# Adding each tile's second expert result by an accumulating gather, on one core

## The chip, the cores and the metric

The kernel runs on one core of a Trainium2 chip. Its time is the device time of one execution in microseconds (us); three executions of the kernel before took 2675.5 to 2685.56 us, with a median of 2682.57. One execution was recorded by the hardware profiler, and all rows below come from it. The engines are called PE (TensorE, matrix products; PEld is its weight load), DVE (VectorE), ACT (ScalarE), POOL (GpSimd) and SP (SyncE, which here issues most of the DMAs).

## The reference

The input x has 2 x 512 tokens of 1024 numbers. Four blocks follow each other, each adding its result to x: a gated cross-attention with a state-like residual, a mixture of eight experts, a cross-attention with 32 heads, and a feed-forward block with emulated fp8 quantisation. The change lies between the second and the third:

```
def _L0_ffn_ref(x, W_gate, b_gate, W_e, b_e):
    logits = x @ W_gate + b_gate
    _, top_idx = jax.lax.top_k(logits, 2)
    y_all = jax.nn.relu(jnp.einsum('bsd,edh->bseh', x, W_e) + b_e)
    y = jnp.take_along_axis(y_all, top_idx[..., None], axis=2)
    return y.mean(axis=2)
...
x = x + jnp.tanh(g_ffn[0]) * _L0_ffn_ref(_layernorm(x, axis=-1), ...)
x = x + jnp.tanh(g_xattn[1]) * _L1_xattn_ref(_layernorm(x, axis=-1), ctx_1024, ctx_1024, 0, mask_SxS2_ff0)
```

Each token's two chosen expert results are averaged, multiplied by one gate, and added to x. Then x is normalised per token for the queries of the cross-attention.

## The kernel before

The 1024 tokens are 8 tiles of 128 (NT = 8), and X stays in on-chip memory (SBUF) as one [128, 8, 1024] f32 tensor. The program is a sequence of blocks; in each, every engine has its own instruction list, and the engines meet through semaphores. Their order is written out by hand. Each engine works through its list in order, so an instruction that waits holds back all that stands behind it on its engine.

In the expert block (function experts_and_cross_attention, L1442) each normalised token row is scattered to two slots in HBM, one for each of its experts. 23 slot tiles (NS) of 128 rows are multiplied by their expert's weights, and the results go to HBM as the tensor e_results (Ys). When all 23 are stored (L1611 to L1613), GpSimd issues 16 indirect gathers (L1616): for each tile t its first and its second expert result, row by row, into two tiles got[t][0] and got[t][1] of 128 x 1024 f32 (512 KB). Each adds 16 to the tile's semaphore s_got[t] when it has landed. After the twelfth gather (t == 5) GpSimd does first_rstd (L1110, L1112), a small reciprocal root for tile 0.

VectorE (L1831 to L1849) has meanwhile prepared the attention's keys. For each tile it waits for both gathers (s_got[t] at 32), adds half the gate times each result to X with one scalar_tensor_tensor each (L1836), and computes the tile's mean and variance: two bn_stats (L1840) and a bn_aggr (L1843). Each add raises s_add, which the attention knows as s_expert_added. After tile 3 VectorE calls first_queries (L1402), which scales and normalises the first query tile (L1404, L1336). ScalarE copies it into a stack (L1166), GpSimd adds the low parts (L1120, function stack), TensorE transposes the stack in four groups (L1252), and VectorE copies each group (L1359, function queries): one after each of the tiles 5, 6 and 7, and one at the end. Then the scores of the first head can start (L1266).

The attention's code stands in cross_attention (L1033), whose functions sync, first_rstd, gpsimd, scalar, tensor and vector are called at the end of the expert block's lists. SP loads the mask (L1093) once s_expert_added has reached 4, and two context tiles after it (L1097), because the mask lies where the first 16 KB of each partition's gather tiles were. ScalarE waits until s_expert_added shows that all adds are done (L1208), since its probabilities lie where other gather tiles were.

Of the kernel before, what the change touches and what calls it, by code (L numbers as in the profile page):

```python
# [14 lines left out]
F32, F32R, BF16 = mybir.dt.float32, mybir.dt.float32r, mybir.dt.bfloat16  # L15
I32, U32 = mybir.dt.int32, mybir.dt.uint32
ALU, ACT, AX = mybir.AluOpType, mybir.ActivationFunctionType, mybir.AxisListType

P = 128
B, S, D = 2, 512, 1024  # L20
TB = S // P
NT = B * TB
# [1010 lines left out]
def cross_attention(k):  # L1033

    nc, a, sem, bank, X = k.nc, k.a, k.sem, k.bank, k.X
# [101 lines left out]
    def scalar(act):  # L1137
        act.preload_act_table_set("exp_and_others")
        def keys(b):
            for t in range(KT1):  # L1140
                n = b * KT1 + t
                if n < KT1:
                    act.wait_ge(s_ctx0, 16 * KT1)
                else:
                    act.wait_ge(s_ctx[t % 2], 16 * (t // 2 + 1))
                if t == 0 and b:
                    act.wait_ge(s_pv, b * W // 2)
                if n >= 2:
                    act.wait_ge(s_kt, 2 * (n - 1))
                act.activation(V[:, t, :, 0, :], ctx_of(n)[:], ACT.Copy)  # L1150
                act.activation(ks[t % 2][:, :, 0:2, :], bc(ctx_of(n)[:], 2, 2), ACT.Copy).then_inc(s_kh, 1)
                if t >= 1:
                    copy(b, t - 1)
            copy(b, KT1 - 1)

        def copy(b, t):
            n = b * KT1 + t
            act.wait_ge(s_kt, 2 * n + 1)
            act.activation(kT[:, 0:4, t * P:t * P + P], bank[2 * (t % 2)].bitcast(F32R).rearrange("p (g q) -> p g q", q=P),
                           ACT.Copy).then_inc(s_kca, 1)  # L1160

        def queries(n):
            act.wait_ge(s_qn, n + 1)
            if n >= 1:
                act.wait_ge(s_S, use_q(n - 2, QG - 1) + 1)
            act.activation(qs[:, :, 0:4:2, :], bc(qn[:], 2, 2), ACT.Copy).then_inc(s_qh, 1)  # L1166

        def probs(w):
            n, h = place(w)
            act.wait_ge(s_m, use_s(n, h) + 1)  # L1170
            act.activation(Pb[:, w % NPB, :], Pb[:, w % NPB, :], ACT.Exp, scale=-1.0, bias=smin[:, n % 2, h:h + 1],  # L1171
                           accum_out=rsum[:, n % 2, h:h + 1]).then_inc(s_p, 1)

        def high_probs(w):
            n, h = place(w)
            j = w // 2 % 2
            if w % 2 == 0 and w >= 4:
                act.wait_ge(s_pv, w // 2 - 1)
            for half, turned, done in ((0, s_t4, s_h4), (1, s_t5, s_h5)):
                act.wait_ge(turned, w + 1)  # L1180
                act.activation(PTh[j][:, 4 * half:4 * half + 4, h % 2, :], bank[4 + half].rearrange("p (c q) -> p c q", q=P),  # L1181
                               ACT.Copy).then_inc(done, 1)

        def outputs(q):
            act.wait_ge(s_pv, q + 1)
            if q >= 2:
                act.wait_ge(s_ob, q - 1)
            act.activation(OT[q % 2][:], bank[6 + q % 2][0:2 * HD1, 0:2 * P], ACT.Copy).then_inc(s_ot, 1)

        def normed(q):  # L1190
            n, p = divmod(q, NP)
            half = p // (NP // 2)
            act.wait_ge(s_ob, q + 1)
            act.wait_ge(s_ri, q + 1)
            if p % (NP // 2) == 0 and n >= 1:
                act.wait_ge(s_add, 2 * n + half - 1)
            for e in range(2):
                h = 2 * p + e
                o = (h % NP) * HD1
                ins = act.activation(ov[:, half, o:o + HD1], bank[6 + q % 2][:, 2 * P + e * HD1:2 * P + (e + 1) * HD1], ACT.Copy,  # L1200
                                     scale=rinv[:, n % 2, h:h + 1])
            ins.then_inc(s_on, 1)

        for b in range(B):
            keys(b)
            if b == 0:
                queries(0)
                act.wait_ge(k.s_expert_added, 2 * NT)  # L1208
            for step in range(W + LAG + 7):
                w = b * W + step  # L1210
                q = step - LAG - 4
                if 0 <= q < W and q % 2 == 0:
                    outputs((b * W + q) // 2)
                q -= 1
                if 0 <= q < W and q % 2 == 0:
                    normed((b * W + q) // 2)
                if LAG <= step < W + LAG:
                    high_probs(w - LAG)
                if 1 <= step < W + 1:
                    probs(w - 1)  # L1220
                if step < W and w % NH1 == (4 if w < NH1 else 1) and w // NH1 + 1 < NT:
                    queries(w // NH1 + 1)
# [219 lines left out]
def experts_and_cross_attention(k):  # L1442
# [4 lines left out]
    nc, a, sem, bank, X = k.nc, k.a, k.sem, k.bank, k.X  # L1447
# [5 lines left out]
    Ys = nc.dram_tensor("e_results", (NS * P, D), F32).ap()  # L1453
# [43 lines left out]
    half = r.take("e_half", [P, 1], F32)  # L1497
# [3 lines left out]
    rh2 = k.Region(wring_at + (2 * RING + 6) * D * 4)  # L1501
    hrow += [rh2.take(f"e_h{t}", [P, D], F32) for t in range(4, NT)]
    rg = k.Region(wring_at)
    got = [[rg.take(f"e_got{t}_{i}", [P, D], F32) for i in range(2)] for t in range(NT)]
    HT0 = [k.Region(wring_at + 2 * RING * D * 4 * b).take(f"e_HT{b}", [P, KD, S], F32) for b in range(B)]

    s_wg, s_be, s_bz = sem("gate_loaded"), sem("expert_biases_loaded"), sem("expert_biases_cleared")
# [37 lines left out]
    with nc.Block() as block:  # L1545
# [43 lines left out]
        @block.gpsimd  # L1589
        def _(pool):  # L1590
            pool.memset(be[:], 0.0).then_inc(s_bz, 1)
            pool.memset(before[:], 1.0).then_inc(s_c, 1)
            pool.wait_ge(s_c, 1)
            pool.affine_select(out=before[:], in_=before[:], compare_op=ALU.is_ge, fill=0.0, base=-1,
                               pattern=[[1, E], [-1, E]], channel_multiplier=0).then_inc(s_c, 1)
            norm_gpsimd(pool)
            pool.memset(ones[:], 1.0).then_inc(s_c, 1)
            pool.memset(lower[:], 1.0).then_inc(s_c, 1)
            pool.wait_ge(s_c, 4)
            pool.affine_select(out=lower[:], in_=lower[:], compare_op=ALU.is_ge, fill=0.0, base=-1,  # L1600
                               pattern=[[1, P]], channel_multiplier=-1).then_inc(s_c, 1)
            pool.iota(step[:], pattern=[[1, NS]], base=0, channel_multiplier=0).then_inc(s_c, 1)
            pool.iota(pidi[:], pattern=[[0, 1]], base=0, channel_multiplier=1).then_inc(s_c, 1)

            pool.wait_ge(s_slot, 1)
            for t in range(NT):
                for i in range(2):
                    pool.indirect_dma_start(out=Hs, out_offset=bass.IndirectOffsetOnAxis(sloti[:, i, t:t + 1], 0),
                                            in_=hrow[t][:], in_offset=None).then_inc(s_fill, 16)

            for j in range(3):  # L1611
                pool.wait_ge(s_ys[j], 16 * ((NS - j + 2) // 3))
            pool.wait_ge(s_used, NS * NU)  # L1613
            for t in range(NT):
                for i in range(2):
                    pool.indirect_dma_start(out=got[t][i][:], out_offset=None, in_=Ys,  # L1616
                                            in_offset=bass.IndirectOffsetOnAxis(sloti[:, i, t:t + 1], 0)
                                            ).then_inc(s_got[t], 16)
                if t == 5:
                    nxt.first_rstd(pool)  # L1620
            nxt.gpsimd(pool)

# [112 lines left out]
        def _(dve):  # L1735
# [94 lines left out]
            dve.wait_ge(s_cd, 1)  # L1830
            for t in range(NT):  # L1831
                dve.wait_ge(s_got[t], 32)
                for i in range(2):
                    if i:
                        dve.wait_ge(s_add, 2 * t + 1)
                    dve.scalar_tensor_tensor(out=X[:, t], in0=got[t][i][:], scalar=half[:], in1=X[:, t],  # L1836
                                             op0=ALU.mult, op1=ALU.add).then_inc(s_add, 1)
                dve.wait_ge(s_add, 2 * t + 2)
                for i in range(2):
                    ins = dve.bn_stats(k.stats[:, t, 6 * i:6 * i + 6], X[:, t, i * 512:i * 512 + 512])  # L1840
                ins.then_inc(s_nst, 1)
                dve.wait_ge(s_nst, t + 1)
                ins = dve.bn_aggr(k.meanvar[:, t], k.stats[:, t])  # L1843
                if t in (0, NT - 1):
                    ins.then_inc(nxt.s_mv, 1)
                if t == 3:
                    first_queries()
                if t >= NT - 3:
                    queries(0, t - NT + 3)  # L1849
# [474 lines left out]
```

## Time and profile before

| | before |
|---|---|
| median of three executions | 2682.57 us (2675.5 to 2685.56) |
| profiled execution, its own time | 2684.42 us |
| its span, first to last instruction | 2682.7 us |
| PE busy | 2333.5 us, 87% |
| DVE busy | 2059.2 us, 77% |
| ACT busy | 1824.7 us, 68% |
| POOL busy | 238.3 us, 9% |
| DMA, mean over the span | 48 GB/s, 129.67 MB |
| 16 gathers of expert results, issued | 1020.7 to 1046.2 us |

Times in the rows are microseconds from the first instruction, unless marked ns. "L1836" is a line of the kernel. A busy share is an average over stages with different limits, so a change in one stage is judged by the rows of that stage, here about 1016 to 1077 us. A timeline row gives the start, the duration, the engine and line, the operation, what is written and read, and how many instructions are merged in it; the brackets at its end tell how long the engine stood idle before and what ended that.

### The profile page before, as it was taken

To read this page: it belongs to the slowest core of one execution; us is meant where nothing else is said; L and a number is where in the kernel's file an instruction comes from. 1 tells how busy PE (TensorE), PEld (TensorE's weight loads), DVE (VectorE), ACT (ScalarE), POOL (GpSimd) and SP (SyncE) were. 2 spreads that over 40 slices of the span, in tenths; PEclk is the share of its full clock that TensorE was granted. 3 is DMA by queue.
4 is the path that set the end of the run, shared out by engine and by line. 5 is a ranking of instruction groups with operands and counts; after the bars stand their busy time and mean duration, and the time that the engine had idled before them with its cause. 6 is when DMAs were issued, how large, how long until landed. Compare 5 with 4: busy or idle time off the path is not lost. (4 is left out here: it accounts for less than half of the span.)

```text
span 2682.7 us, 37731 instructions
## 1 busy us (share of the span) xinstructions
PE 2333.5 (87%) x12950; PEld 1850.9 (69%) x12950; DVE 2059.2 (77%) x3555; ACT 1824.7 (68%) x4187; POOL 238.3 (9%) x231
## 2 busy tenths in 40 slices
PE   6998889965399993899998999994299999999998
PEld 4665666643277773788887888884277778778777
DVE  4556666644388887899997999996987988989875
ACT  3566565642277772798887888896875766767754
POOL 1111111121200003010000101001300000000000
PEclk7689787767699995899998999997599999999999
DMA  8000000000665625000000000000000000000003
GB/s 317 1 1 1 1 1 1 1 0 2 233 223 182 222 105 200 1 1 1 1 1 36 9 9 9 1 9 24 12 24 17 24 21 20 21 20 24 21 9 126
DMA packets 33921, 129.67 MB, mean 48 GB/s; under 512 B 5466, under 2 KB 7539, under 8 KB 29060
## 3 DMA queue, kind: packets, MB, share of 16 engines
q1 hardware_dynamic: 29124, 110.49, 11.7%
q0 software_dynamic: 4608, 16.78, 1.6%
q8 instruction: 105, 1.72, 0.3%
q14 instruction: 84, 0.69, 0.1%
HBM read 161.33 MB, written 40.89 MB: 75 GB/s over the span
## 5 line engine op out<-in xcount | busy, mean ns | idle before, releaser
L1370 DVE CUSTOM_DVE_ANT_0 a_probs<-psum,mask 128x1024 f32<-128x1024 f32 x256 | 310.5, 1214 | 53.9 <-PE psum L1266 53.8
L1379 DVE TENSOR_TENSOR a_PT_lo<-psum,a_PT_hi 128x512 fp32r<-128x512 f32 x512 | 328.6, 683 | 14.1 <-ACT a_PT_hi L1181 14.0
L1181 ACT ACTIVATE a_PT_hi<-psum 128x512 fp32r<-128x512 f32 x512 | 277.1, 592 | 84.3 <-PE psum L1278 84.1
L1171 ACT ACTIVATE a_probs<-a_probs,a_smin 128x1024 f32<-128x1024 f32 x256 | 294.6, 1151 | 27.5 <-DVE a_smin L1370 27.5
L1278 PE MATMUL psum<-ident,a_probs 128*128 128x128 f32 x2048 | 277.6, 278 | 17.4 <-DVE a_PT_lo L1379 15.6
L1278 PEld LDWEIGHTS psum<-ident,a_probs 128*128 128x128 f32 x2048 | 234.0, 142 | 67.1 <-issue 32.4
L1295 PE MATMUL psum<-a_PT_hi,a_V 128*64 128x256 f32 x1024 | 278.2, 299 | 1.4 <-DVE a_PT_lo L1379 1.4
L1824 DVE TENSOR_TENSOR We_lo<-We_raw,We_hi 128x2048 fp32r<-128x2048 f32 x92 | 209.8, 2292 | 60.0 <-ACT We_hi L1658 59.9
L1295 PE MATMUL psum<-a_PT_lo,a_V 128*32 128x256 f32 x1024 | 236.3, 280 | 0.0
L1658 ACT ACTIVATE We_hi<-We_raw 128x2048 fp32r<-128x2048 f32 x92 | 176.2, 1918 | 78.4 <-PE psum L1727 56.2
L1979 ACT ACTIVATE f_v<-f_raw,f_inv 128x128 f32<-128x128 bf16 x512 | 156.1, 390 | 45.3 <-PE psum L2091 37.9
L1266 PE MATMUL psum<-a_kT,a_qT 128*128 128x512 f32 x512 | 178.3, 431 | 7.1 <-DVE a_qT L1359 5.0
L2139 PE MATMUL psum<-f_W1T_hi,f_DT_hi 128*128 128x512 f32 x448 | 180.5, 403 | 3.5 <-DVE f_DT_lo L2228 3.5
L2107 PE MATMUL psum<-f_W0T_hi,f_XT_hi 128*128 128x512 f32 x448 | 181.0, 404 | 0.0
L2107 PE MATMUL psum<-f_W0T_lo,f_XT_hi 128*128 128x512 f32 x448 | 175.4, 392 | 0.0
L2107 PE MATMUL psum<-f_W0T_hi,f_XT_lo 128*128 128x512 f32 x448 | 175.3, 391 | 0.0
L2139 PE MATMUL psum<-f_W1T_hi,f_DT_lo 128*128 128x512 f32 x448 | 175.1, 391 | 0.0
L2139 PE MATMUL psum<-f_W1T_lo,f_DT_hi 128*128 128x512 f32 x448 | 174.8, 390 | 0.0
L1986 ACT ACTIVATE f_v<-f_v,f_scale 128x128 f32<-128x128 f32 x512 | 156.2, 392 | 0.0
L2091 PE MATMUL psum<-ident,f_v 128*128 128x128 f32 x512 | 79.9, 307 | 86.5 <-ACT f_v L1986 86.5
L1725 PE MATMUL psum<-We_hi,e_HT_hi 128*128 128x512 f32 x368 | 149.0, 405 | 0.0
L1295 PEld LDWEIGHTS psum<-a_PT_hi,a_V 128*64 128x64 f32 x1024 | 138.7, 135 | 8.8 <-DVE a_PT_lo L1379 1.8
(300 smaller groups left out, 5269.1 us busy)
## 6 DMA issues: line engine op xcount, KB each, us to landing
We_raw<-in_we SPq DMA_DIRECT2D x92, 1024.0 KB
f_raw<-in_w SPq DMA_DIRECT2D x56, 256.0 KB, 2.6
e_hs<-e_slots SPq DMA_DIRECT2D x23, 512.0 KB, 3.4
e_results<-e_y SPq DMA_DIRECT2D x23, 512.0 KB, 2.6
X<-in_x SPq DMA_DIRECT2D x8, 512.0 KB, 8.2
out_x<-X SPq DMA_DIRECT2D x8, 512.0 KB, 2.6
f_x<-out_x SPq DMA_DIRECT2D x8, 512.0 KB, 6.6
out_x<-f_x SPq DMA_DIRECT2D x8, 512.0 KB
```

The source lines that it names most:

```text
L1171: act.activation(Pb[:, w % NPB, :], Pb[:, w % NPB, :], ACT.Exp, scale=-1.0, bias=smin[:, n % 2, h:h + 1], accum_out=rsum[:, n % 2, h:h + 1 ...
L1181: act.activation(PTh[j][:, 4 * half:4 * half + 4, h % 2, :], bank[4 + half].rearrange("p (c q) -> p c q", q=P), ACT.Copy).then_inc(done, 1)
L1266: ins = pe.matmul(bank[2 * (u % 2) + half], qT[n % 2][:, h, :], kT[:, h // REP, 512 * half:512 * half + 512], start=True, stop=True)
L1278: ins = pe.transpose(bank[4 + half][:, c * P:c * P + P], Pb[:, w % NPB, cols], k.ident[:])
L1295: ins = pe.matmul(dst, vals, pt[q % 2][:, c].rearrange("p e q -> p (e q)"), start=c == 0 and pt is PTh, stop=last and pt is PTh)
L1370: dve.tensor_tensor_reduce(Pb[:, w % NPB, :], sc, mask[:, n % TB], -1.0, 3e38, ALU.add, ALU.min, smin[:, n % 2, h:h + 1]).then_inc(s_m, 1)
L1379: dve.tensor_tensor(PTl[j][:, c, h % 2, :], bank[4 + half].rearrange("p (c q) -> p c q", q=P), PTh[j][:, c, h % 2, :].bitcast(F32), ALU.su ...
L1658: act.activation(Wh[(j * NU + u) % RING][:], raw[:, 2 * u:2 * u + 2, :], ACT.Copy).then_inc(s_whi, 1)
L1824: dve.tensor_tensor(Wl[g % RING][:], raw[:, 2 * u:2 * u + 2, :], Wh[g % RING][:].bitcast(F32), ALU.subtract).then_inc(s_wlo, 1)
L1986: ins = act.activation(v[i % 2][:, c, :], v[i % 2][:, c, :], ACT.Copy, scale=sc[:, i % 4, c:c + 1])
L2107: pe.matmul(bank[t % 4], x[:, t, kc, :], w[:, kc, :], start=i == 0, stop=False)
L2139: ins = pe.matmul(o, DT[t % 2][x][:, c, :], W1[w][:, c, cols], start=i == 0 and f > 0, stop=i == len(steps) - 1)
```

## The change

The second gather of a tile no longer goes to a tile of its own. It is issued with compute_op add, and so adds the second result to the first one in got[t] as it lands. It waits until the first gather of that tile has landed. GpSimd's order is: the first gathers of tiles 0 to 3; then, alternating, the second gather of tile t - 3 and the next first one; at the end the second gathers of tiles 5, 6 and 7. first_rstd stands after the second gather of tile 5, which is the fourteenth of the sixteen. VectorE adds once per tile. The waits that counted two adds per tile count one; SP's wait for 4 adds ahead of the mask is as it was, and the gather tiles are now half as many, so that 4 adds free the same bytes.

```
-                act.wait_ge(k.s_expert_added, 2 * NT)
+                act.wait_ge(k.s_expert_added, NT)
...
-    got = [[rg.take(f"e_got{t}_{i}", [P, D], F32) for i in range(2)] for t in range(NT)]
+    got = [rg.take(f"e_got{t}", [P, D], F32) for t in range(NT)]
...
-            for t in range(NT):
-                for i in range(2):
-                    pool.indirect_dma_start(out=got[t][i][:], out_offset=None, in_=Ys,
-                                            in_offset=bass.IndirectOffsetOnAxis(sloti[:, i, t:t + 1], 0)
+            def gather(t, i):
+                if i:
+                    pool.wait_ge(s_got[t], 16)
+                    pool.indirect_dma_start(out=got[t][:], out_offset=None, in_=Ys,
+                                            in_offset=bass.IndirectOffsetOnAxis(sloti[:, 1, t:t + 1], 0),
+                                            compute_op=ALU.add).then_inc(s_got[t], 16)
+                else:
+                    pool.indirect_dma_start(out=got[t][:], out_offset=None, in_=Ys,
+                                            in_offset=bass.IndirectOffsetOnAxis(sloti[:, 0, t:t + 1], 0)
                                             ).then_inc(s_got[t], 16)
-                if t == 5:
+
+
+            for t in range(NT + 3):
+                if t < NT:
+                    gather(t, 0)
+                if t >= 3:
+                    gather(t - 3, 1)
+                if t == 8:
                     nxt.first_rstd(pool)
...
                 dve.wait_ge(s_got[t], 32)
-                for i in range(2):
-                    if i:
-                        dve.wait_ge(s_add, 2 * t + 1)
-                    dve.scalar_tensor_tensor(out=X[:, t], in0=got[t][i][:], scalar=half[:], in1=X[:, t],
-                                             op0=ALU.mult, op1=ALU.add).then_inc(s_add, 1)
-                dve.wait_ge(s_add, 2 * t + 2)
+                dve.scalar_tensor_tensor(out=X[:, t], in0=got[t][:], scalar=half[:], in1=X[:, t],
+                                         op0=ALU.mult, op1=ALU.add).then_inc(s_add, 1)
+                dve.wait_ge(s_add, t + 1)
```

## Rows read from the trace of the kernel before

**Rows 1.** Busy time by engine (times instructions), granted clock, DMA share, rate, one window

```profile
1034.44:1074.95 40.51, 4.75 (x32) 4.22 (x32) 39.64 (x47) 1.91 (x1) 15.68 (x11) 0.50 0.43 167
```

The columns after the length are PE, PEld, DVE, ACT, POOL, PEclk, DMA share and GB/s.

**Rows 2.** Waits from 1016 to 1080: who, for whom, us in total, times, longest

```profile
PE psum L1252 <- POOL a_qs L1120: 24.8, 1, 24.8
...
PE psum L1266 <- DVE a_qT L1359: 5.0, 1, 5.0
```

**Rows 3.** Timelines of ScalarE and TensorE around the first queries and scores

```profile
1051.61 1.91 ACT L1166 ACTIVATE a_qs<-a_qn 128x2048 fp32r<-128x2048 f32 x1 [17.68 <-DVE a_qn L1336]
...
1075.01 2.08 PE L1266 MATMUL psum<-a_kT,a_qT 128*128 128x512 f32 x4 [5.04 <-DVE a_qT L1359]
```

**Rows 4.** Timeline of VectorE from its first add to its last query copies

```profile
1034.44 2.60 DVE L1836 SCALAR_TENSOR_TENSOR X<-e_got,e_half,X 128x1024 f32<-128x1024 f32 x2
1037.07 1.29 DVE L1840 BATCH_NORM_STATS2 stats<-X 128x6 f32<-128x512 f32 x2
1038.40 0.21 DVE L1843 BATCH_NORM_AGGREGATE meanvar<-stats 128x2 f32<-128x12 f32 x1
1038.52 2.55 DVE L1836 SCALAR_TENSOR_TENSOR X<-e_got,e_half,X 128x1024 f32<-128x1024 f32 x2
...
1050.76 0.81 DVE L1336 TENSOR_SCALAR a_qn<-X,meanvar,a_rq 128x1024 f32<-128x1024 f32 x1
...
1055.57 5.27 DVE L1836 SCALAR_TENSOR_TENSOR X<-e_got,e_half,X 128x1024 f32<-128x1024 f32 x2
...
1062.32 1.17 DVE L1359 CAST a_qT<-psum 128x1024 fp32r<-128x1024 f32 x1
1063.41 2.60 DVE L1836 SCALAR_TENSOR_TENSOR X<-e_got,e_half,X 128x1024 f32<-128x1024 f32 x2
...
1072.65 2.30 DVE L1359 CAST a_qT<-psum 128x1024 fp32r<-128x1024 f32 x2
```

**Rows 5.** All adds of expert results: ns min/median/max, first and last start

```profile
L1836 DVE SCALAR_TENSOR_TENSOR X<-e_got,e_half,X x16: 1230/1285/3952, 1034.4 to 1069.9; 128x1024 f32<-128x1024 f32 x16
```

**Rows 6.** Timeline of GpSimd: gathers, first_rstd, query stack

```profile
1020.70 1.10 POOL L1616 DMA_INDIRECT e_got<-e_results,e_sloti  x1 [313.84 <-DMA e_results<-e_y]
...
1024.60 0.94 POOL L1616 DMA_INDIRECT e_got<-e_results,e_sloti  x1 [0.31 <-issue]
1025.85 0.94 POOL L1616 DMA_INDIRECT e_got<-e_results,e_sloti  x1 [0.30 <-issue]
...
1038.70 1.14 POOL L1110 TENSOR_SCALAR vareps<-meanvar 128x1 f32<-128x1 f32 x1 [2.17 <-DVE meanvar L1843]
1039.92 1.59 POOL L1112 TENSOR_TENSOR rstd<-vareps,mhalf 128x1 f32<-128x1 f32 x1
1041.70 1.05 POOL L1616 DMA_INDIRECT e_got<-e_results,e_sloti  x1 [0.19 <-issue]
...
1053.60 4.84 POOL L1120 TENSOR_TENSOR a_qs<-a_qn,a_qs 128x2048 fp32r<-128x2048 f32 x1 [6.44 <-ACT a_qs L1166]
```

**Rows 7.** Landing of the gathers issued at 1020.70 and at 1024.60

```profile
DMA to landing us min/median/max: 4.6/4.6/4.6
...
DMA to landing us min/median/max: 6.2/6.2/6.2
```

**Rows 8.** A window while gathers run, columns as in Rows 1

```profile
1036.00:1038.00 2.00, 0.00 (x0) 0.00 (x0) 1.97 (x3) 0.00 (x0) 0.53 (x1) 0.50 1.03 416
```

**Rows 9.** The 16 scatters of normalised rows to HBM: ns to issue, landing

```profile
L1608 POOL DMA_INDIRECT e_slots<-e_h,e_sloti x16: 947/952/2363, 684.0 to 705.9; - x16
...
DMA to landing us min/median/max: 3.9/12.6/14.7
```

**Rows 10.** SP's issue of the mask, and its landing

```profile
1041.10 0.33 SPq L1093 DMA_DIRECT2D mask<-in_mask  x1
...
DMA to landing us min/median/max: 8.2/8.2/8.2
```

## The prediction

> **What bounds the kernel now.** The change touches one place: the handover from the experts to the cross-attention, where both expert results of each 128-token tile are gathered from HBM and added to X. So I read that place and not the averages of the page. First the window of it, from VectorE's first add to its last copy of queries [rows 1]: 40.51 us, of which VectorE is busy 39.64, while TensorE has 4.75 and ScalarE 1.91. VectorE sets this stretch alone. The waits say what hangs on it [rows 2]: TensorE waits 24.8 us for GpSimd's query stack and then for VectorE's query copies; its first scores start at 1075.01 [rows 3], 0.06 after VectorE's last copy ends (1072.65 + 2.30 = 1074.95 [rows 4]). Whatever VectorE finishes earlier here starts the attention earlier, and nothing after that point is tied to the clock. So the question is when VectorE ends its list, and I take 1074.95 as the mark.
>
> In VectorE's timeline [rows 4] the reader is to see one tile's work: two adds, 2.60 us together, two statistics of 1.29 together, an aggregate of 0.21; the next tile starts 4.08 after the last (1034.44 to 1038.52). None of these rows has idle time before it, so the gathers are ahead of VectorE now. After tile 3 come the scaled queries (1050.76), after tiles 5 to 7 the query copies (1062.32 and, two of them, 1072.65).
>
> **What is removed.** Eight of the sixteen adds [rows 5], 1.29 us each: 8 x 1.29 = 10.3 us at most. A tile then takes 4.08 - 1.29 = 2.79. One add in the rows is stretched: the pair at 1055.57 takes 5.27 instead of 2.57, the longest single one 3.95 [rows 4, 5]. It lies beside GpSimd's query stack, 1053.60 to 1058.44 [rows 6], and ends 1.08 after that (1055.57 + 3.95 = 1059.52). I keep this stall as the rows show it: an add that comes up while GpSimd stacks ends 1.08 us after the stack does.
>
> **What is added: a wait on GpSimd.** The second gather of a tile waits until the first has landed. Behind it in GpSimd's order stand the other gathers, the small first_rstd and the query stack. Today a gather takes 1.25 us of GpSimd with its gap (1024.60 to 1025.85 [rows 6]). The first gather lands 4.6 us after its issue, at 1025.3; the fourth issue ends at 1025.54, so the first wait costs nothing. The fourth lands 6.2 after 1024.60, at 1030.8 [rows 7], and its partner is the eleventh issue, some 8.7 us after it. Lag three covers the waits as long as the transfers keep up. first_rstd now stands behind 14 gathers instead of 12, and takes 1038.70 to 1041.51 today [rows 6]; it would end near 1042. Its result is needed only after tile 3, at 1045.6 at the earliest, so this costs nothing; without that slack of 3.6 us it would delay all the rest by what is missing.
>
> **What is changed: the transfer itself.** An accumulating gather must fetch a tile's 512 KB from HBM, and its old 512 KB from SBUF, and write the sum. No row shows one. The plain gathers run the DMA engines full: share 1.03 at 416 GB/s [rows 8], which is 1.26 us for each 512 KB; I use 1.25. From below: 1.25, if the old values are fetched beside the rest (less than a plain gather there is no reason for, as it moves at least as much). From above: nothing overlaps, a gather alone of 4.6 [rows 7] and the shortest scatter of 3.9 to write it [rows 9], 8.5 us each. Between these I take 2.5: the engines are full, so twice the bytes to read are twice the time; it is nearest to the row at 416 GB/s. The issue on GpSimd I leave at 0.94 (+0.3); the longest indirect issue in the trace is 2.36 [rows 9], the upper end.
>
> The Trainium skill ("DMA: Bandwidth & Descriptors", section "SDMA does more than copy") says that the engines' ADD reduces two streams element by element, up to 2048 elements on trn2. A row of a tile has 1024, so by it one operation per row with two streams is read: the 2.5 us, and the sum below; by the plain rows alone it would be 1.25 and the sum of the first rival. No row here shows which.
>
> **The sum, at 2.5 us.** The four plain gathers ahead have landed at 1030.8. Then accumulating and plain ones alternate, 3.75 a pair: tile 0 is complete at 1033.3, tiles 1 to 4 at 1037.1, 1040.8, 1044.6 and 1048.3, then, with no plain ones left, tiles 5 to 7 at 1050.8, 1053.3 and 1055.8. Into this falls the attention's mask. SP issues it after four adds, which were tiles 0 and 1 (1041.10 [rows 10]) and are now tiles 0 to 3, since the count of 4 is unchanged: after 1045.8. It and two context loads are 2304 KB, 5.6 us at the same rate, and push the last tiles to at most 1058.9 and 1061.4. That the mask comes about 5 us later costs nothing: it takes 8.2 us [rows 10], and its first reader comes after the mark.
>
> VectorE: tile 0 at 1034.44 as before (it comes from the keys, not from the gathers), tile 1 at 1037.23, tile 2 at 1040.8 and tile 3 at 1044.55 (both now wait for their gather, 0.8 and 1.0 us), ended 1047.3. Scaled queries, 0.9: 1048.2. ScalarE's copy, 1.91 [rows 3]: 1050.2. GpSimd's stack, 4.84: 1055.1; its last gather is issued by then (the plain one of tile 7 lands at 1045.8). Meanwhile tile 4, at 1049.0 with some of the mask before it, to 1051.8. Tile 5's add stands behind the stack and ends at 1056.2, the tile at 1057.7, its query copy (1.09 to the next instruction) at 1058.8. Tile 6 at 1058.9, with its copy 1062.8. Tile 7 to 1065.6; the last two copies, 2.30: **1067.9**. That is 7.0 us before 1074.95. Of the 10.3 removed, 3.3 come back: 1.7 at tiles 2 and 3, the rest because tile 5 meets the whole stack sooner.
>
> The profiled execution took 2684.42 us (span 2682.7), 1.85 above the median of the runs, 2682.57. Its own time would become 2677.4; I forecast **2675.6** from the median.
>
> **Rivals.** (1) *Accumulating is free*, 1.25 us a transfer. All gathers have landed by 1051.4 with the mask, no tile waits: tile 3 ends at 1045.6, the stack runs to 1053.3, tile 5's add ends at 1054.4, the list at 1066.0: 9.0 us gained, 2673.6. For it: the old values lie in SBUF, not in HBM. Against: the share of 1.03 leaves no free engine time.
>
> (2) *The accumulating gather is slow, and the transfers set the end: slower than before.* One in-order queue carries all sixteen, so with a us each tile 7 is complete at 1030.8 + 4 x 1.25 + 8a + 5.6 = 1041.4 + 8a, and the list ends 2.79 + 2.30 later, at 1046.5 + 8a. It passes 1074.95 from a = 3.56 us on; each us more costs 8. At a = 5 it is 1086.5, +11.5 us, 2694.1; at the upper end of 8.5 +39.5, 2722. For it: reads and writes of one row hang on each other, and scatters have landing times of 12.6 [rows 9], which I put down to their queue. Against: gathers overlap well now, at the full 416 GB/s [rows 8].
>
> (3) *GpSimd's issue becomes the bound.* At 2.36 an accumulating issue, a pair takes 3.9, first_rstd ends near 1050 instead of 1042, the last gather is out at 1055, the stack runs to 1060: 5 us later than in the sum, with 2 more at the queries. The gain is gone: 2682.6. For it: descriptors for a second read; against: gathers and scatters both have a shortest issue of 0.94 [rows 6, 9].
>
> **How the numbers follow.** Forecast (a from about 1.9 to 3.1) 0.45; rival (1) 0.25; rival (2) 0.24; rival (3) 0.06. A measurement of this kernel tells about 0.5% from no change, 13.4 us: faster is below 2669.2, slower above 2696.0. No case gains more than 10.3 us, so faster by over 0.5% needs scatter of the runs (2675.5 to 2685.56 before) on top of rival (1) or the forecast: 0.09. Slower needs a above 5.2, the upper half of rival (2): 0.12. Within: 0.79. Range 2667 to 2692: below it reaches past rival (1) by some scatter, above it takes in rival (3) and rival (2) up to a = 4.7; about 0.14 lie outside. The forecast's own range is 2669 to 2683.
>
> **What would show it.** The DMA share while the accumulating gathers run, and the spacing of their landings: 2.5 us, or 1.25, or over 3.56. VectorE's tiles 1.3 us shorter; waits of about 1 us ahead of tiles 2 and 3, for gathers; one add stretched behind GpSimd's stack; the issue on GpSimd still 0.94; the first scores near 1068. If VectorE has long idle times at tiles 4 to 7, or the POOL queue's issues take over 2 us, the forecast is wrong. A change of the time that does not appear between 1034 and 1075 would make all of it wrong.

## The result and the profile after

The changed kernel took 2670.44 us (median of 12 executions, 2666.79 to 2681.57), the kernel before, run beside it, 2682.3 us (12, 2672.87 to 2692.78): a ratio of 0.9959, 95% interval 0.9945 to 0.9972. That is faster by about 11 us, within 0.5%. The profiled execution took 2677.42 us, against 2684.42 before: 7.0 us less, just what had been forecast for it (2677.4). Two more timings of the same change gave 0.9975 (0.9961 to 0.9989, and 0.9959 to 0.9992), which is 6.7 us. The first experiments ask which of these numbers is the change's.

First the window of the handover, from VectorE's first add to the end of its last query copy (called VectorE's list below), as in [rows 1] (PE, PEld, DVE, ACT, POOL, clock, DMA share, GB/s):

```profile
1034.12:1068.50 34.38, 4.75 (x32) 4.22 (x32) 29.23 (x38) 1.91 (x1) 18.05 (x12) 0.50 0.80 218
```

It has 34.38 us where it had 40.51. VectorE's busy time fell by 10.4 (39.64 to 29.23), the window by 6.1: so VectorE now stands idle for 5.1 us of it, where it had 0.9. Its timeline shows where, against [rows 4]:

```profile
1034.12 1.28 DVE L1845 SCALAR_TENSOR_TENSOR X<-e_got,e_half,X 128x1024 f32<-128x1024 f32 x1
1035.44 1.29 DVE L1849 BATCH_NORM_STATS2 stats<-X 128x6 f32<-128x512 f32 x2
...
1038.27 1.28 DVE L1845 SCALAR_TENSOR_TENSOR X<-e_got,e_half,X 128x1024 f32<-128x1024 f32 x1 [1.30 <-DMA e_got<-e_results,e_sloti]
...
1041.95 1.28 DVE L1845 SCALAR_TENSOR_TENSOR X<-e_got,e_half,X 128x1024 f32<-128x1024 f32 x1 [0.84 <-DMA e_got<-e_results,e_sloti]
...
1045.72 1.28 DVE L1845 SCALAR_TENSOR_TENSOR X<-e_got,e_half,X 128x1024 f32<-128x1024 f32 x1 [0.92 <-DMA e_got<-e_results,e_sloti]
...
1053.76 3.27 DVE L1845 SCALAR_TENSOR_TENSOR X<-e_got,e_half,X 128x1024 f32<-128x1024 f32 x1 [1.50 <-DMA e_got<-e_results,e_sloti]
...
1066.20 2.30 DVE L1359 CAST a_qT<-psum 128x1024 fp32r<-128x1024 f32 x2
```

The reader sees one add a tile, and in the brackets four waits for gathers that were not there before, at tiles 1, 2, 3 and 5. Tile 5's add is stretched to 3.27 as one of tile 5's was before. The list ends at 1068.50, and the first scores follow:

```profile
1068.56 2.08 PE L1266 MATMUL psum<-a_kT,a_qT 128*128 128x512 f32 x4 [3.72 <-DVE a_qT L1359]
```

GpSimd's timeline, against [rows 6] (L1621 is a plain gather, L1617 an accumulating one):

```profile
1024.13 0.94 POOL L1621 DMA_INDIRECT e_got<-e_results,e_sloti  x1 [0.30 <-issue]
1025.37 1.59 POOL L1617 DMA_INDIRECT e_got<-e_results,e_sloti  x1 [0.31 <-issue]
...
1047.21 1.59 POOL L1617 DMA_INDIRECT e_got<-e_results,e_sloti  x1 [1.42 <-DMA e_got<-e_results,e_sloti]
...
1051.47 4.49 POOL L1120 TENSOR_TENSOR a_qs<-a_qn,a_qs 128x2048 fp32r<-128x2048 f32 x1 [2.66 <-ACT a_qs L1166]
```

An accumulating gather takes GpSimd 1.59 us to issue, a plain one 0.94; among all eight the range is 1.54 to 2.57. Only the last one waits for its first gather, 1.42 us, and GpSimd then stands idle for 2.66 before the query stack: the wait cost nothing. Last, a window while both kinds of gathers run, against [rows 8], and the issue and landing of the accumulating gathers of tiles 1, 2 and 3:

```profile
1038.00:1040.00 2.00, 0.00 (x0) 0.00 (x0) 1.70 (x2) 0.00 (x0) 1.70 (x2) 0.50 1.03 244
```

```profile
L1617 POOL DMA_INDIRECT e_got<-e_results,e_sloti x1: 1542/1542/1542, 1028.5 to 1028.5; - x1
DMA to landing us min/median/max: 9.7/9.7/9.7
...
L1617 POOL DMA_INDIRECT e_got<-e_results,e_sloti x1: 1749/1749/1749, 1031.7 to 1031.7; - x1
DMA to landing us min/median/max: 10.3/10.3/10.3
L1617 POOL DMA_INDIRECT e_got<-e_results,e_sloti x1: 1829/1829/1829, 1035.0 to 1035.0; - x1
DMA to landing us min/median/max: 10.7/10.7/10.7
```

The DMA share is as full as before, 1.03, but the bytes counted fall from 416 GB/s to 244 in this window, and to 278 over 1038 to 1046. The three landed at 1038.2, 1042.0 and 1045.7: 3.7 to 3.8 us apart, with one plain gather between two of them. With 1.25 for the plain one, an accumulating gather costs the transfers about 2.5 us.

### The profile page after: what moved, and what is told of

Its sections match the earlier page's. It is cut to its first block and busy times, and to the rows that moved or that the text cites. A ratio compares the mean times of both kernels' runs of the same rounds, so it can differ in the third digit from the quotient of the medians.

```text
span 2675.7 us, 37723 instructions
## 1 busy us (share of the span) xinstructions
PE 2333.1 (87%) x12950; PEld 1848.3 (69%) x12950; DVE 2049.8 (77%) x3547; ACT 1824.4 (68%) x4187; POOL 242.1 (9%) x231
## 5 line engine op out<-in xcount | busy, mean ns | idle before, releaser
L1181 ACT ACTIVATE a_PT_hi<-psum 128x512 fp32r<-128x512 f32 x512 | 277.1, 593 | 83.5 <-PE psum L1278 83.1
```

## The experiments

**What of the 11 us is the change's.** The changed kernel and the kernel before were timed again on one chip, together with two parts of the change.

> The changed kernel once more, to see where the measured difference (ratio 0.9959, about 11 us) comes from when the two profiled executions differ by 7.0 us (2684.42 and 2677.42). Theory A (the stage alone): the change is worth what its stage shows, 6.0 to 6.5 us, so a ratio near 0.9976; what the medians show beyond it is the scatter of the granted TensorE clock between executions, which in the changed kernel's executions goes with the time (2666.8 us at 0.898, 2681.6 at 0.891). The profile of this run then shows the list of VectorE from 1034 end 6 us sooner than before, whatever its span. Rival B (the change also gains elsewhere): the ratio comes out near 0.9959 again and the later stages' windows are shorter than before by 4 us or more, at the same clock.

Measured: ratio 0.9975, interval 0.9961 to 0.9989; 2672.54 us (12 executions) against 2677.88 (35 of the kernel before). VectorE's list took 33.33 us in its profile, 7.2 less than before:

```profile
1033.88 1.27 DVE L1845 SCALAR_TENSOR_TENSOR X<-e_got,e_half,X 128x1024 f32<-128x1024 f32 x1
1036.96 1.28 DVE L1845 SCALAR_TENSOR_TENSOR X<-e_got,e_half,X 128x1024 f32<-128x1024 f32 x1 [0.24 <-DMA e_got<-e_results,e_sloti]
...
1064.91 2.30 DVE L1359 CAST a_qT<-psum 128x1024 fp32r<-128x1024 f32 x2
```

Tile 1 waited 0.24 us here instead of 1.30; so the list itself moves by a microsecond from one execution to the next. This is theory A's number. Rival B's 0.9959 did not come back, but the two intervals overlap, so the ratio alone does not exclude it.

> The kernel before, unchanged, timed against itself. Theory A: its ratio to itself strays from 1 by up to 0.2%, its executions show clocks between 0.890 and 0.898 with the same slope of time against clock (about 1.85 us for 0.001) as the changed kernel's, and at one clock the two kernels differ by 6 to 7 us. Rival B: at one clock they differ by 10 us or more, or the changed kernel's clocks are higher throughout, which would make the clock a part of the change.

Measured: ratio to itself 1.001 (0.9994 to 1.0026), list 40.50 us. The mean granted clocks were 0.889 to 0.894 in its 12 executions and 0.888 to 0.898 in the 35 beside it, and in every kernel the time falls as the clock rises, by 1.7 to 2.4 us for each 0.001. Read off a straight line through its executions at 0.8945, the kernel before takes 2678.1 us (35 executions), the changed one 2673.7 and 2673.1 (the 12 of the first timing, the 12 of this one). That is 4.4 to 5.0 us, and not the 6 to 7 that I expected; but part of the gain lies in the clock itself. The handover runs at a granted clock of 0.50 (1.2 GHz), so taking some 6.5 us of it away raises the mean over 2680 us by 6.5 x 0.39 / 2680 = 0.0009, worth 1.7 us on that line. With it the two kernels differ by 6 to 7 us. The clocks of the kernel before in the first timing are not in its record, so whether its remaining 4 us are the clock's scatter stays open; the two later timings, with 29 and 35 executions of the kernel before, agree with the stage. Against rival B speaks what lies outside the stage. From the end of the list to the last instruction there are 1605.2 to 1607.8 us in three profiles with two adds a tile (the first, this run's and the next run's), and 1605.8 to 1608.6 in the three of the changed kernel; the list begins at 1029.8 to 1034.4 in the former and at 1033.9 to 1039.5 in the latter. So nothing beyond this scatter is gained ahead of the handover or behind it.

> The new order of the gathers (second gathers three tiles behind, first_rstd after the fourteenth), but plain gathers into sixteen tiles and two adds per tile. Theory A: no stage gain; VectorE's list ends 40.5 us after its first add as before, ratio 1 within 0.25%. Rival C (the order itself helps, by first landings spread over the tiles): the list ends 2 us or more sooner.

Against the changed kernel, in part:

```
             def gather(t, i):
-                if i:
-                    pool.wait_ge(s_got[t], 16)
...
-                    pool.indirect_dma_start(out=got[t][:], out_offset=None, in_=Ys,
+                pool.indirect_dma_start(out=got[t][i][:], out_offset=None, in_=Ys,
...
-                dve.scalar_tensor_tensor(out=X[:, t], in0=got[t][:], scalar=half[:], in1=X[:, t],
+                for i in range(2):
...
+                    dve.scalar_tensor_tensor(out=X[:, t], in0=got[t][i][:], scalar=half[:], in1=X[:, t],
...
```

Measured: ratio 1.0002 (0.9988 to 1.0016), list 40.49 us (1033.81 to 1074.30).

```profile
1033.81 2.60 DVE L1841 SCALAR_TENSOR_TENSOR X<-e_got,e_half,X 128x1024 f32<-128x1024 f32 x2
...
1072.00 2.30 DVE L1359 CAST a_qT<-psum 128x1024 fp32r<-128x1024 f32 x2
```

The order by itself moves nothing, and first_rstd behind the fourteenth gather costs nothing either: theory A, against C.

> The second gathers are left out, and so the second expert's result is missing from the sum; VectorE adds once per tile. Theory A (accumulating costs the transfers 2.5 us each, and only those waits come back): VectorE no longer waits for a gather, its tiles follow each other every 2.79 us, and its list ends 31 to 32 us after its first add, against 34.4 in the changed kernel and 40.5 before. Rival D (the idle times ahead of tiles 1 to 3 and 5 are not the transfers'): they stay, and the list takes 34 us or more.

```
             for t in range(NT + 3):
                 if t < NT:
                     gather(t, 0)
-                if t >= 3:
-                    gather(t - 3, 1)
...
-                dve.wait_ge(s_got[t], 32)
+                dve.wait_ge(s_got[t], 16)
```

Measured: list 30.90 us, just under the 31 to 32 expected, ratio 0.9963 (0.9949 to 0.9978). First the window of VectorE's list, then its add of tile 5 from the timeline:

```profile
1029.54:1060.44 30.90, 4.75 (x32) 4.22 (x32) 30.31 (x39) 1.91 (x1) 8.01 (x5) 0.50 0.22 81
```

```profile
1044.06 4.92 DVE L1843 SCALAR_TENSOR_TENSOR X<-e_got,e_half,X 128x1024 f32<-128x1024 f32 x1
```

No wait for a gather is left: VectorE is busy 30.31 of the 30.90 us. One add per tile, with nothing to wait for, is worth 9.6 us. So the waits ahead of tiles 1 to 3 and 5 are the transfers', and rival D falls. Tile 5's add now meets the stack almost from its beginning, and is stretched to 4.92.

**What an accumulating gather costs, and where.** Two further edits, with the changed kernel beside them once more.

> The accumulating gathers move half as much: 512 of the 1024 columns, 128 rows each as before (the rows are taken from other places of the results, so the second expert's part of the sum is not the right one). Theory A (twice the bytes to read are twice the time, whatever the rows): an accumulating gather now costs the transfers 1.25 us, VectorE's waits ahead of tiles 1 to 3 go, and its list takes 31 to 32 us from its first add, as without second gathers (30.9). Rival E (an accumulating gather costs by its rows, each a read, an add and a write of its own): it stays near 2.5 us, the waits stay, and the list takes 33 to 34.4 us as in the changed kernel.

```
-                    pool.indirect_dma_start(out=got[t][:], out_offset=None, in_=Ys,
+                    pool.indirect_dma_start(out=got[t][:, 0:D // 2], out_offset=None, in_=Ys.rearrange("n (h d) -> (n h) d", h=2),
...
```

Measured: list 31.67 us (1033.78 to 1065.45), ratio 0.997 (0.9955 to 0.9986). The waits ahead of tiles 1 to 3 went; one wait stayed, at tile 5:

```profile
1039.25 1.23 DVE L1845 SCALAR_TENSOR_TENSOR X<-e_got,e_half,X 128x1024 f32<-128x1024 f32 x1
...
1052.02 1.97 DVE L1845 SCALAR_TENSOR_TENSOR X<-e_got,e_half,X 128x1024 f32<-128x1024 f32 x1 [3.56 <-DMA e_got<-e_results,e_sloti]
```

So half the bytes cost less, and rival E, by which the cost stays at 2.5 us, is out. Theory A's 1.25 is not shown: the accumulating gathers of tiles 0 to 4 landed 5.5 to 6.5 us after their issue, without a growing delay, so here GpSimd's issues, some 3.2 us a pair, set the pace, and half the bytes cost at most 3.2 - 1.25, about 1.95 us. Nor does the DMA share show the engines free in this stretch:

```profile
1030.00:1038.00 8.00, 2.51 (x16) 2.14 (x16) 7.15 (x12) 1.96 (x4) 6.56 (x5) 0.50 1.01 263
```

So the cost may lie near that bound, with a part that goes by the rows. How the 2.5 us divide between rows and bytes stays open.

> The second gather of a tile directly behind its first one on GpSimd, first_rstd after tile 5; all else as in the changed kernel. Theory A: each second gather now waits on GpSimd for its first one to land, about 7 us a tile; the last is issued near 1075, the query stack behind it runs to about 1080, and VectorE's list ends near 1092, 23 us later than in the changed kernel: slower than before by 15 to 18 us, ratio near 1.006. Rival F (the lag matters little, because the landings are behind anyway): the list ends within 3 us of the changed kernel's, 1068.

```
-            for t in range(NT + 3):
-                if t < NT:
-                    gather(t, 0)
-                if t >= 3:
-                    gather(t - 3, 1)
-                if t == 8:
+            for t in range(NT):
+                gather(t, 0)
+                gather(t, 1)
+                if t == 5:
                     nxt.first_rstd(pool)
```

Measured: 2706.79 us (4 executions), ratio 1.011 (1.008 to 1.0141) where 1.006 was expected, 29 us slower than before. From the first gather's issue to the end of the list there are 83.5 us (1014.49 to 1097.99), against 48.3 in the changed kernel (1020.23 to 1068.50).

```profile
1034.85 1.54 POOL L1617 DMA_INDIRECT e_got<-e_results,e_sloti  x1 [4.57 <-DMA e_got<-e_results,e_sloti]
1036.70 0.96 POOL L1621 DMA_INDIRECT e_got<-e_results,e_sloti  x1 [0.30 <-issue]
1043.21 1.54 POOL L1617 DMA_INDIRECT e_got<-e_results,e_sloti  x1 [5.55 <-DMA e_got<-e_results,e_sloti]
...
1064.70 1.55 POOL L1617 DMA_INDIRECT e_got<-e_results,e_sloti  x1 [10.38 <-DMA e_got<-e_results,e_sloti]
```

```profile
1067.25 0.15 DVE L1404 TENSOR_SCALAR a_rq<-rstd 128x1 f32<-128x1 f32 x1 [14.59 <-POOL rstd L1112]
```

Theory A holds in kind: each accumulating gather waits on GpSimd for its plain one, and all behind it waits too. Its 7 us a tile were too few. The row shows 8.4 (1034.85 to 1043.21), and 13 at tile 5, whose plain gather stood behind the mask; first_rstd, behind it on GpSimd, came late and held VectorE for 14.6 us. The lag of three tiles, with all that stands behind the waits, is worth 35 us.

> Tile 1 takes its second result by a plain gather into a tile of its own and a second add, the other seven tiles accumulate. Theory A: the transfers save 1.25 us ahead of tiles 1 to 7 and VectorE spends 1.28 us more in the time in which it waited for tile 1; the list takes about 1 us less than in the changed kernel (34.4 and 33.3 us in two executions), 32.3 to 33.2. Too little for the time to show; the ratio is between 0.996 and 0.999. Rival D (the waits are not the transfers'): the list is longer by 1.3 us.

```
...
+                if i and t == 1:
+                    pool.indirect_dma_start(out=got_second[:], out_offset=None, in_=Ys,
...
+                if t == 1:
+                    dve.scalar_tensor_tensor(out=X[:, t], in0=got_second[:], scalar=half[:], in1=X[:, t],
...
```

The waits that count adds count one more.

Measured: list 33.00 us (1025.56 to 1058.56), ratio 0.9976 (0.9958 to 0.9993). The waits ahead of tiles 1 to 3 went, as expected, but the list is within the spread of the changed kernel's own (34.38, 33.33, and 32.86 in the next run): not a version to prefer.

> The changed kernel a third time, beside the three others. Theory A (6.0 to 7.2 us from the stage alone): ratio between 0.9965 and 0.9985. Rival B (about 11 us): between 0.995 and 0.9965. VectorE's list takes 33 to 34.5 us.

Measured: ratio 0.9975 (0.9959 to 0.9992), list 32.86 us (1039.54 to 1072.40), just under the 33 to 34.5 expected. Theory A again.

**Why the gain stops at tile 5.** Each of the next three versions ran once, so each list stands on one profile.

> SP loads the mask after six adds instead of four, so behind tile 5. Theory G (tile 5 is held twice, by the mask in its gather's way and by GpSimd's stack, and either alone is enough): VectorE's wait for tile 5's gather (1.5 to 2.1 us in the changed kernel) goes, but its add is stretched by the stack all the longer, and the list stays at 32.9 to 34.4 us. Rival H (the mask alone holds the end): the list takes 31 to 32 us.

```
-        sp.wait_ge(k.s_expert_added, 4)
+        sp.wait_ge(k.s_expert_added, 6)
```

Measured: list 33.76 us (1027.90 to 1061.66).

```profile
1042.57 1.28 DVE L1845 SCALAR_TENSOR_TENSOR X<-e_got,e_half,X 128x1024 f32<-128x1024 f32 x1
1045.34 4.86 DVE L1845 SCALAR_TENSOR_TENSOR X<-e_got,e_half,X 128x1024 f32<-128x1024 f32 x1
```

Tile 5's wait is gone, its add is stretched to 4.86 instead, and the list is as long as it was: theory G, not H. This run also gives the accumulating gather by itself, since here three of them follow each other with neither a plain one nor the mask between:

```profile
L1617 POOL DMA_INDIRECT e_got<-e_results,e_sloti x1: 1540/1540/1540, 1034.4 to 1034.4; - x1
DMA to landing us min/median/max: 10.7/10.7/10.7
L1617 POOL DMA_INDIRECT e_got<-e_results,e_sloti x1: 1616/1616/1616, 1037.3 to 1037.3; - x1
DMA to landing us min/median/max: 10.2/10.2/10.2
L1617 POOL DMA_INDIRECT e_got<-e_results,e_sloti x1: 1597/1597/1597, 1040.4 to 1040.4; - x1
DMA to landing us min/median/max: 9.6/9.6/9.6
```

They landed at 1045.1, 1047.5 and 1050.0, 2.4 to 2.5 us apart.

> GpSimd's first query stack covers one head of 32 (the low parts of the other heads of tile 0 are left out). Theory G: tile 5's add is no longer stretched, but it and tile 6 wait for gathers behind the mask, and the list is at most 1 us shorter than the 32.9 to 34.4 us of the changed kernel. Rival I (the stack alone holds the end): the list takes 31 to 32 us.

```
...
+            h = slice(0, 1) if n == 0 else slice(0, NH1)
-            pool.tensor_tensor(qs[:, :, 1:4:2, :], bc(qn[:], 2, 2), qs[:, :, 0:4:2, :].bitcast(F32), ALU.subtract
+            pool.tensor_tensor(qs[:, h, 1:4:2, :], bc(qn[:, h], 2, 2), qs[:, h, 0:4:2, :].bitcast(F32), ALU.subtract
...
```

Measured: list 33.50 us (1027.70 to 1061.20).

```profile
1046.54 1.28 DVE L1846 SCALAR_TENSOR_TENSOR X<-e_got,e_half,X 128x1024 f32<-128x1024 f32 x1 [1.49 <-DMA e_got<-e_results,e_sloti]
...
1052.30 1.28 DVE L1846 SCALAR_TENSOR_TENSOR X<-e_got,e_half,X 128x1024 f32<-128x1024 f32 x1 [1.83 <-DMA e_got<-e_results,e_sloti]
```

Nothing is stretched, but tiles 5 and 6 wait for gathers behind the mask, and the list is no shorter: theory G, not I.

> The two edits together (the low parts of 31 heads of tile 0 left out). Theory G: nothing holds tiles 5 to 7 any more but VectorE's own work, and the list takes 30.5 to 31.5 us, 2 to 3 us less than in the changed kernel. If it stays at 33, tile 5's delay is from something else.

Measured: list 29.43 us (1030.23 to 1059.66), 3.4 to 5 us less than the changed kernel's; more than theory G's 2 to 3, and its list shorter than the 30.5 expected.

```profile
1046.96 1.23 DVE L1846 SCALAR_TENSOR_TENSOR X<-e_got,e_half,X 128x1024 f32<-128x1024 f32 x1
```

Tile 5 starts without a wait and is not stretched. So two things hold it in the changed kernel, one behind the other, and taking one away uncovers the other. The short stack leaves out low parts, so the last two are no versions to use; of those that compute the whole result, none beats the changed kernel by more than its own list moves.

## Why the prediction was right, and where it was off

*The bound and the place.* Right: the time went between 1034 and 1075. The list ended at 1068.50, forecast 1067.9; the first scores at 1068.56, forecast near 1068. The sum behind it was about 1 us early on the way: tile 3's result landed at 1045.7, where it had 1044.55, and the stack, at 4.49 us where it took 4.84, gave some of that back. In three profiles of the changed kernel the list was 6.1, 7.2 and 7.7 us shorter than 40.51, forecast 7.0.

*The price of the accumulating gather.* Right: 2.5 us taken, 2.4 to 2.5 measured. This term carried the sum. At 1.25 the first rival would have been right, and leaving the second gathers out shows about what it promised, 9.6 us for 9.0. By the sum, at 3.56 the gain would have been gone. The Trainium skill ("DMA: Bandwidth & Descriptors", section "SDMA does more than copy") calls the engines' ADD an elementwise reduction of two streams; the landings fit that, at twice a plain gather's 1.25. The reason given, twice the bytes to read, is not shown as such: with half the bytes the cost was at most 1.95, and 1.25 was not seen. So the size is measured, and that it came out of this reason is argued.

*The cost on GpSimd.* Off: the issue was left at 0.94, and it is 1.54 to 1.6 where nothing stretches it. Eight of them are 5 us more on GpSimd. It cost nothing here, since a pair's issues (1.27 + 1.9 = 3.2 us) stay below a pair's transfers (3.7), and the stack still found GpSimd idle, by 2.66 us in the first profile; in the third profile of the changed kernel that slack was 0.56 us. Rival (3) had its mechanism half way. The prediction had named issues of over 2 us as a sign against it: tile 4's took 2.57, and in the third profile those of tiles 5 to 7 took 2.07 to 2.66. They came without the delay that rival (3) had put behind them.

*The waits ahead of the tiles.* Tiles 2 and 3 were forecast to wait 0.8 and 1.0 us: 0.84 and 0.92. Tile 1 was forecast to wait for nothing, and waited 1.30, 0.24 and nothing in three profiles: the first gathers' landings vary by that much, and the sum had only 0.1 us to spare there.

*The mask.* Its size was right: from tile 4's to tile 7's accumulating gather the landings took 13.0 us (1049.4 to 1062.4), against 7.4 with the mask issued later, and 5.6 were forecast. What it holds was seen too narrowly: the sum had tile 5 behind the stack alone. Its gather, behind the mask, landed at 1053.8, 1.5 us after VectorE was free, and 2.1 in the other two profiles. The end was not touched, because the stack held tile 5 anyway, as the two single edits show.

*The stretched add.* Right in kind: an add of tile 5 ended 1.07 after GpSimd's stack (1057.03 against 1055.96); 1.08 was taken from [rows 4, 6].

*The wait on GpSimd.* Right that the lag covers it: 1.42 us once, in GpSimd's idle time. Without the lag it is 35 us.

*The time.* Forecast 2675.6; measured 2670.44, inside the range, with the kernel before at 2682.3; the part of that difference beyond the stage stays open, as said above. The two later timings, 0.9975, are 6.7 us. All three lie within 0.5%, as the largest chance had it. That the profiled execution met its forecast to 0.02 us is luck, as the executions of the changed kernel lie up to 15 us apart.

## What to carry to other kernels

An add moved from an engine into a DMA is not free: here a full queue took twice as long for such a transfer, 2.5 us where a plain one took 1.25. It pays where the engine is the bound and the transfers run ahead of it, and only until they become the bound; compare the engine's time a tile with the transfers' time a tile before it is done for all tiles. The wait between two transfers into the same tile belongs several tiles behind, so that it finds the first one landed, and what stands behind it on the issuing engine must be able to wait.

## What the runs showed of the hardware

- A 512 KB gather that accumulates in SBUF costs the DMA engines 2.4 to 2.5 us, a plain one 1.25. While they run the DMA share stays full, and the counted rate falls from 416 GB/s to 278 where both kinds alternate (share 1.06, 1038 to 1046), and to 209 where accumulating ones run alone (share 1.05, 1042 to 1044 in the run with the mask later). 512 KB in 2.45 us are 214 GB/s: so that rate does not seem to count what is read to be added.
- Issuing an accumulating gather takes GpSimd 1.54 to 1.6 us where nothing stretches it, a plain one 0.94.
- Times of one kernel went with the mean granted clock over the span: 2666.8 us at 0.898 and 2681.6 us at 0.891 with the same instructions. Against that scatter a change of 7 us needs several sets of runs, or the window of its stage in the profile.
